# Four engine orders of a feed-forward call planned anew, with one product and seven subtractions moved

### What is the reference?

```python
def _L0_ffn_ref(x, gate_q, gate_absmax, up_q, up_absmax, down_q, down_absmax):
    Wg = dequant_nf4(gate_q, gate_absmax, (M, HD))   # M = 1792, HD = 512
    Wu = dequant_nf4(up_q, up_absmax, (M, HD))
    Wd = dequant_nf4(down_q, down_absmax, (HD, M))   # NF4_CODE[q] * absmax, blocks of 64
    g = jnp.einsum('bsh,mh->bsm', x, Wg)
    u = jnp.einsum('bsh,mh->bsm', x, Wu)
    h = jax.nn.silu(g) * u
    return jnp.einsum('bsm,hm->bsh', h, Wd)

x = x + 0.5 * _L0_ffn_ref(_layernorm(x), ...)
x = x + _L0_attn_ref(_layernorm(x), ...)             # 32 heads, causal
x = x + 0.5 * _L0_ffn_ref(_layernorm(x), ...)
```

### What does the change do?

The four strings that give the order of the items in the first call are replaced. GpSimd's `sum` item, which made the difference and then the product with the scales, becomes two items, `sum` and `mul`. The low parts of the first half's activations (`hlo`, 128x1024) are computed by VectorE instead of GpSimd. TensorE's `angles` item (the transposes of the rotary tables) and ScalarE's copy of it move to the end of their strings. What each item computes is the same.

```diff
--- before.py
+++ after.py
@@ -274,51 +274,57 @@
 
         FFN_ORDER = {
             "pe": """
-                xturn:0 xturn:1 xturn:2 xturn:3 turn:0 xturn:4 gate:0.0.0 gate:0.0.1 xturn:5 xturn:6 xturn:7 turn:1 gate:0.1.0
-                gate:0.1.1 gate:1.0.0 gate:1.0.1 gate:1.1.0 turn:2 gate:1.1.1 gate:2.0.0 gate:2.0.1 gate:2.1.0 turn:3 gate:2.1.1
-                gate:3.0.0 gate:3.0.1 turn:4 gate:3.1.0 gate:3.1.1 gate:4.0.0 turn:5 gate:4.0.1 gate:4.1.0 gate:4.1.1 turn:6
-                gate:5.0.0 gate:5.0.1 gate:5.1.0 turn:7 gate:5.1.1 gate:6.0.0 gate:6.0.1 turn:8 gate:6.1.0 gate:6.1.1 gate:7.0.0
-                turn:9 gate:7.0.1 gate:7.1.0 gate:7.1.1 turn:10 gate:8.0.0 gate:8.0.1 gate:8.1.0 turn:11 gate:8.1.1 gate:9.0.0
-                gate:9.0.1 turn:12 gate:9.1.0 gate:9.1.1 gate:10.0.0 turn:13 gate:10.0.1 gate:10.1.0 gate:10.1.1 turn:14 gate:11.0.0
-                gate:11.0.1 gate:11.1.0 turn:15 gate:11.1.1 gate:12.0.0 gate:12.0.1 gate:12.1.0 turn:16 gate:12.1.1 gate:13.0.0
-                gate:13.0.1 gate:13.1.0 gate:13.1.1 turn:17 down:0 down:1 turn:18 down:2 down:3 turn:19 down:4 angles:0 down:5 turn:20
-                down:6
+                xturn:0 xturn:1 xturn:2 turn:0 xturn:3 xturn:4 xturn:5 gate:0.0.0 xturn:6 xturn:7 gate:0.0.1 turn:1
+                gate:0.1.0 gate:0.1.1 gate:1.0.0 turn:2 gate:1.0.1 gate:1.1.0 gate:1.1.1 gate:2.0.0 turn:3 gate:2.0.1
+                gate:2.1.0 gate:2.1.1 turn:4 gate:3.0.0 gate:3.0.1 gate:3.1.0 gate:3.1.1 turn:5 gate:4.0.0 gate:4.0.1
+                gate:4.1.0 gate:4.1.1 turn:6 gate:5.0.0 gate:5.0.1 turn:7 gate:5.1.0 gate:5.1.1 gate:6.0.0 turn:8
+                gate:6.0.1 gate:6.1.0 gate:6.1.1 turn:9 gate:7.0.0 gate:7.0.1 gate:7.1.0 gate:7.1.1 turn:10 gate:8.0.0
+                gate:8.0.1 turn:11 gate:8.1.0 gate:8.1.1 gate:9.0.0 gate:9.0.1 turn:12 gate:9.1.0 gate:9.1.1 gate:10.0.0
+                turn:13 gate:10.0.1 gate:10.1.0 gate:10.1.1 turn:14 gate:11.0.0 gate:11.0.1 gate:11.1.0 turn:15
+                gate:11.1.1 gate:12.0.0 gate:12.0.1 gate:12.1.0 turn:16 gate:12.1.1 gate:13.0.0 gate:13.0.1 gate:13.1.0
+                gate:13.1.1 turn:17 down:0 down:1 down:2 turn:18 down:3 turn:19 down:4 turn:20 down:5 down:6 angles:0
             """,
             "act": """
-                A3:0 B1:0.0 A1:0.0 B3:0 B2:0 B4:0 A1:0.1 B4:1 B1:0.1 A1:1.0 A3:1 B1:1.0 B3:1 xn:0 xn:1 xn:2 xhi:0 xn:3 xhi:1 xhi:2
-                xhi:3 B2:1 hi:0 A1:1.1 xn:4 B1:1.1 xn:5 xn:6 xhi:4 xn:7 A1:2.0 B4:2 silu:0.0 A3:2 B1:2.0 B3:2 xhi:5 xhi:6 B2:2 A1:2.1
...
-                B3:18 B2:18 A1:18.1 B1:18.1 silu:13.1 B1:19.0 A1:19.0 hi:17 B3:19 A3:19 B2:19 B4:19 A1:19.1 hhi:2 B1:19.1 B1:20.0
-                A1:20.0 hhi:3 hi:18 A3:20 B3:20 B2:20 B4:20 hhi:4 A1:20.1 B1:20.1 hhi:5 hi:19 angles:0 hhi:6 hi:20
+                B1:0.0 A1:0.0 B3:0 B2:0 B4:0 A3:0 A1:0.1 B1:0.1 A3:1 A1:1.0 B2:1 B1:1.0 B4:1 B3:1 xn:0 xn:1 xn:2 xn:3
+                xhi:0 B1:1.1 xhi:1 hi:0 xhi:2 xhi:3 A1:1.1 xn:4 xn:5 B3:2 A1:2.0 xhi:4 xhi:5 B2:2 B1:2.0 xn:6 xn:7 B4:2
+                A1:2.1 A3:2 xhi:6 xhi:7 B1:2.1 B4:3 A1:3.0 silu:0.0 hi:1 B2:3 silu:0.1 B3:3 B1:3.0 A3:3 A1:3.1 B1:3.1 hi:2
...
+                A1:19.1 B3:19 B1:19.0 B2:19 A1:20.0 hhi:2 A3:19 B4:20 B1:19.1 hhi:3 B3:20 B1:20.0 B2:20 A1:20.1 hi:18
+                hhi:4 B1:20.1 A3:20 hi:19 hhi:5 hi:20 hhi:6 angles:0
             """,
             "dve": """
-                neg:0.0 pos:0.0 neg:0.1 stats:0 pos:0.1 stats:1 neg:1.0 xlo:0 xlo:1 xlo:2 xlo:3 pos:1.0 lo:0 neg:1.1 pos:1.1 xlo:4
-                neg:2.0 hid:0.0 xlo:5 xlo:6 pos:2.0 xlo:7 lo:1 neg:2.1 pos:2.1 neg:3.0 hid:0.1 pos:3.0 neg:3.1 pos:3.1 hid:1.0 neg:4.0
...
-                hid:12.0 pos:17.0 neg:17.1 lo:16 hid:12.1 pos:17.1 neg:18.0 hid:13.0 pos:18.0 neg:18.1 pos:18.1 hid:13.1 lo:17
-                neg:19.0 pos:19.0 neg:19.1 pos:19.1 lo:18 neg:20.0 pos:20.0 neg:20.1 pos:20.1 lo:19 lo:20
+                neg:0.0 pos:0.0 neg:0.1 stats:0 pos:0.1 stats:1 pos:1.0 neg:1.0 xlo:0 pos:1.1 xlo:1 lo:0 xlo:2 xlo:3
+                neg:1.1 xlo:4 neg:2.0 xlo:5 pos:2.0 neg:2.1 xlo:6 xlo:7 pos:2.1 hid:0.0 lo:1 neg:3.0 pos:3.0 hid:0.1
+                neg:3.1 pos:3.1 hid:1.0 lo:2 neg:4.0 pos:4.0 neg:4.1 pos:4.1 hid:1.1 neg:5.0 pos:5.0 neg:5.1 lo:3 hid:2.0
...
+                hid:13.1 neg:18.1 neg:19.0 lo:17 neg:19.1 pos:19.0 hlo:2 pos:19.1 hlo:3 neg:20.0 pos:20.0 neg:20.1 lo:18
+                hlo:4 pos:20.1 hlo:5 lo:19 hlo:6 lo:20
             """,
             "pool": """
-                shift:0 a2:0 shift:1 a2:1 pair:0 rstd:0 sum:0 rstd:1 shift:2 a2:2 pair:1 sum:1 shift:3 a2:3 pair:2 sum:2 shift:4 a2:4
...
-                sum:15 shift:17 a2:17 pair:16 sum:16 shift:18 a2:18 pair:17 hlo:0 sum:17 hlo:1 shift:19 pair:18 a2:19 sum:18 hlo:2
-                shift:20 pair:19 hlo:3 a2:20 sum:19 hlo:4 pair:20 hlo:5 sum:20 hlo:6
+                shift:0 a2:0 shift:1 a2:1 pair:0 rstd:0 sum:0 mul:0 rstd:1 shift:2 a2:2 pair:1 sum:1 mul:1 shift:3 a2:3
+                pair:2 sum:2 mul:2 shift:4 a2:4 pair:3 sum:3 shift:5 mul:3 a2:5 pair:4 sum:4 shift:6 mul:4 a2:6 pair:5
...
+                pair:17 shift:19 sum:17 a2:19 mul:17 pair:18 shift:20 sum:18 a2:20 pair:19 mul:18 sum:19 mul:19 pair:20
+                sum:20 mul:20
             """,
         }
 
@@ -702,18 +708,21 @@
                 pool.tensor_tensor(lines[:, line_slot("N", n), :], lines[:, line_slot("N", n), :], lines[:, line_slot("A3", n), :],
                                    ALU.add).then_inc(neg_whole, 1)
 
-            def scale_unit(n):
-
-                if MADE[n] < MT:
-                    shape, absmax = (2, E // NF4_BLOCK), absmax_gu[:, :, MADE[n]:MADE[n] + 1, :].rearrange("p a t b -> p a (t b)")
-                else:
-                    shape, absmax = (KT, 2 * P // NF4_BLOCK), absmax_d[:, :, 4 * (MADE[n] - MT):4 * (MADE[n] - MT) + 4]
+            def sum_unit(n):
+
                 pool.wait_ge(neg_whole, n + 1)
                 pool.wait_ge(pos_merged, POS_MERGES * (n + 1))
                 if n >= 2:
                     pool.wait_ge(w_turned, n - 1)
                 pool.tensor_tensor(w_scaled[n % 2][:, :], lines[:, line_slot("P", n), :], lines[:, line_slot("N", n), :],
                                    ALU.subtract).then_inc(summed, 1)
+
+            def multiply_unit(n):
+
+                if MADE[n] < MT:
+                    shape, absmax = (2, E // NF4_BLOCK), absmax_gu[:, :, MADE[n]:MADE[n] + 1, :].rearrange("p a t b -> p a (t b)")
+                else:
+                    shape, absmax = (KT, 2 * P // NF4_BLOCK), absmax_d[:, :, 4 * (MADE[n] - MT):4 * (MADE[n] - MT) + 4]
                 pool.wait_ge(summed, n + 1)
                 wv = w_scaled[n % 2][:, :].rearrange("p (a b n) -> p a b n", a=shape[0], b=shape[1])
                 pool.tensor_tensor(wv, wv, absmax.unsqueeze(3).broadcast_to([P, *shape, NF4_BLOCK]),
@@ -768,15 +777,14 @@
                         pool.tensor_copy(ident_f16[:, :], ident[:, :]).then_inc(const_set, 1)
                         pool.memset(all_ones[:, :], 1.0).then_inc(const_set, 1)
                 if kind == "sum":
+                    sum_unit(at_item[0])
+                if kind == "mul":
                     n = at_item[0]
                     if n == 0:
                         pool.wait_ge(first_loaded, 16 * FIRST_CONSTS)
                     if MADE[n] == MT:
                         pool.wait_ge(consts_loaded, 16 * CONSTS)
-                    scale_unit(n)
-                if kind == "hlo":
-                    j = at_item[0]
-                    hs_lo(pool, j + 1, j % 2, 0, DOWN[0][j], first_hs_ready)
+                    multiply_unit(n)
 
 
             inverse_deviation(0, ST)
@@ -1180,6 +1188,9 @@
                     norm_lo(0, at_item[0])
                 if kind == "lo":
                     split_lo(at_item[0])
+                if kind == "hlo":
+                    j = at_item[0]
+                    hs_lo(dve, j + 1, j % 2, 0, DOWN[0][j], first_hs_ready)
                 if kind == "hid":
                     hidden(half_unit(0, *at_item), at_item[1], *at_item)
             for p in range(DU):
```

More of the change, by code:

```diff
@@ L289, in macaron_block @@
-                xhi:3 B2:1 hi:0 A1:1.1 xn:4 B1:1.1 xn:5 xn:6 xhi:4 xn:7 A1:2.0 B4:2 silu:0.0 A3:2 B1:2.0 B3:2 xhi:5 xhi:6 B2:2 A1:2.1
-                xhi:7 hi:1 B4:3 B1:2.1 A1:3.0 silu:0.1 B1:3.0 B3:3 A3:3 B2:3 A1:3.1 silu:1.0 B1:3.1 B4:4 A1:4.0 B1:4.0 B3:4 silu:1.1
-                hi:2 A3:4 B2:4 A1:4.1 B4:5 silu:2.0 B1:4.1 A1:5.0 B1:5.0 A3:5 B3:5 silu:2.1 hi:3 B2:5 A1:5.1 B4:6 B1:5.1 silu:3.0
-                A1:6.0 B1:6.0 B3:6 hi:4 A3:6 B2:6 silu:3.1 A1:6.1 B4:7 B1:6.1 A1:7.0 silu:4.0 hi:5 B1:7.0 A3:7 B3:7 B2:7 A1:7.1
@@ L293, in macaron_block @@
[L293 to L296, removed]
@@ L297, in macaron_block @@
-                A3:14 B1:14.0 silu:9.1 B3:14 B2:14 A1:14.1 B4:15 silu:10.0 B1:14.1 hi:13 A1:15.0 B1:15.0 A3:15 B3:15 B2:15 silu:10.1
```

(52 more changed lines are left out.)

### Where does the old version spend its time?

One profiled execution on the slowest core, in us unless ns is written; L12 is line 12 of the kernel. 1 busy time (PEld: TensorE's weight loads), 2 busy tenths in 40 slices (PEclk: granted clock), 3 DMA queues, 4 the chain that ended last, 5 costly groups with the idle time before them and its releaser, 6 DMA issues.

```text
span 891.2 us, 13288 instructions
## 1 busy us (share of the span) xinstructions
PE 821.2 (92%) x4876; PEld 582.3 (65%) x4876; DVE 538.9 (60%) x871; ACT 444.6 (50%) x585; POOL 343.6 (39%) x392
## 2 busy tenths in 40 slices
PE   0799998999989999898999999998899999999998
PEld 0578777877868778543443444432688888888886
DVE  5787888787635787965888888882471111112222
ACT  6876778776615332324687787879221111111110
POOL 5787888879931175610344453222110000000000
PEclk9899999999999999966999999999999999999999
DMA  7334334343438121313101110000202222224555
GB/s 193 125 141 140 144 142 165 149 160 119 189 131 301 47 71 54 102 37 96 29 11 37 38 38 23 16 3 1 95 1 95 95 95 98 96 100 151 200 198 195
DMA packets 38538, 91.85 MB, mean 103 GB/s; under 512 B 12478, under 2 KB 21438, under 8 KB 31308
## 3 DMA queue, kind: packets, MB, share of 16 engines
q1 hardware_dynamic: 38460, 91.01, 30.1%
q10 hardware_dynamic: 16, 0.01, 0.0%
HBM read 62.29 MB, written 28.45 MB: 102 GB/s over the span
## 4 chain that ended last, share of the span: by engine, by line
PE 61%; DVE 17%; ACT 8%; issue 7%; POOL 6%; DMA 1%; SPq 0%; DVEq 0%; POOLq 0%; ACTq 0%
PE ps L1417 7%; PE ps L1418 7%; PE ps L1419 7%; PE ps L1649 6%; DVE maxima L1244 6%; PE ps L1572 5%; PE ps L1437 4%; PE ps L1439 4%; PE ps L1438 4%; PE ps L1631 3%; ACT lines L891 3%; DVE ps L1100 2%; DVE ps L1096 2%; POOL w_scaled L715 2%; ACT probs L1022 1%
## 5 line engine op out<-in xcount | busy, mean ns | idle before, releaser
L1244 DVE TENSOR_REDUCE maxima<-ps 128x1 f32<-128x512 f32 (+3 forms) x320 | 183.3, 630 | 33.1 <-PE ps L1578 24.3
L1022 ACT ACTIVATE probs<-ps,qk_unscale 128x1024 f32<-128x1024 f32 (+1 forms) x192 | 164.5, 898 | 67.9 <-PE ps L1631 66.2
L1417 PE MATMUL ps<-xT_hi,wT 128*128 128x512 f32 x448 | 179.2, 400 | 9.7 <-DVE wT L1108 7.4
L1418 PE MATMUL ps<-xT_hi,wT 128*128 128x512 f32 x448 | 177.0, 395 | 0.0
L1419 PE MATMUL ps<-xT_lo,wT 128*128 128x512 f32 x448 | 177.0, 395 | 0.0
L1115 DVE TENSOR_TENSOR hid<-silu_g,ps 128x512 f32<-128x512 f32 (+1 forms) x56 | 38.3, 685 | 132.2 <-PE ps L1419 131.5
L1572 PE MATMUL ps<-stack_k,stack_q 48*128 48x512 f16 (+3 forms) x384 | 106.3, 344 | 6.2 <-DVE maxima L1244 4.7
L845 POOL TENSOR_SCALAR_AFFINE_SELECT probs<-probs 128x256 f32<-128x256 f32 x128 | 52.2, 409 | 153.3 <-ACT probs L1022 153.3
L1417 PEld LDWEIGHTS ps<-xT_hi,wT 128*128 128x128 f32 x448 | 85.7, 191 | 29.6 <-DVE wT L1108 10.1
L1419 PEld LDWEIGHTS ps<-xT_lo,wT 128*128 128x128 f32 x448 | 85.7, 191 | 18.4
L904 ACT ACTIVATE silu_g<-ps 128x512 f32<-128x512 f32 x56 | 33.0, 592 | 129.3 <-PE ps L1419 129.2
(11 more groups left out here) (138 smaller groups left out, 1376.0 us busy)
## 6 DMA issues: line engine op xcount, KB each, us to landing
wT<-weights_split SPq DMA_DIRECT2D x35, 1024.0 KB, 4.8
weights_split<-wT SPq DMA_DIRECT2D x21, 1024.0 KB, 3.9
codes<-in_L_ffn_gate_q SPq DMA_DIRECT2D x14, 256.0 KB, 3.0
codes<-in_L_ffn_up_q SPq DMA_DIRECT2D x14, 256.0 KB, 3.3
codes<-in_L_ffn_down_q SPq DMA_DIRECT2D x14, 256.0 KB, 3.0
raw_w<-in_L_attn_qkv_w SPq DMA_DIRECT2D x4, 768.0 KB, 6.0
stack_q<-qk_rows SPq DMA_DIRECT2D x42, 64.0 KB
stack_k<-qk_rows SPq DMA_DIRECT2D x42, 64.0 KB
```

Of the source, the lines that this page charges most:

```text
L1022: act.activation(probs[step % 3][pair][:, :, c:HALF], ps[:, 2 * pair:2 * pair + 2, c:HALF], ACT.Exp, scale=qk_unscale[:, 1:2]).then_inc(ex ...
L1244: dve.tensor_reduce(maxima[:, c // BANK, st, heads[0]:heads[-1] + 1:2], ps[:, side_bank(item), 0:len(heads) * width].rearrange("p (j n) -> ...
L1417: pe.matmul(bank, w[0], xT_hi[:, kt, cols], start=kt == 0, stop=False)
L1418: pe.matmul(bank, w[1], xT_hi[:, kt, cols], start=False, stop=False)
```

### What were the times without the change?

| | |
|---|---|
| median of 3 runs | 892.52 us (888.47 to 892.65) |
| profiled execution | 892.93 us, span 891.2 us |
| mean granted TensorE clock | 0.975 |
| busy, TensorE matmul | 821.2 us (92%) |
| busy, VectorE | 538.9 us (60%) |
| busy, ScalarE | 444.6 us (50%) |
| busy, GpSimd | 343.6 us (39%) |

### What was predicted before the run?

The prediction took TensorE to bound the first feed-forward call once started. Its terms, -2.3 - 3.5 + 1.5 = -4.3 us, plus perhaps 1 us of granted clock regained, led to 887.5 us, range 879 to 895 us.

### Faster or slower?

Change in run time: -1.5%.

| | before | changed |
|---|---|---|
| median | 892.59 us (888.47 to 896.09, 4 runs) | 878.50 us (877.73 to 880.94, 4 runs) |
| profiled execution | 892.93 us, span 891.2 us | 877.73 us, span 875.8 us |
| mean granted TensorE clock | 0.975 | 0.977 |

The ratio is 0.9849, with a 95% interval of 0.9802 to 0.9895: 14 us faster.

A forecast was written before the change was run, and what follows sets the result against it.

The forecast's parts named there:

- TensorE is the bound once it has started: First feed-forward call: matmul rows follow one another almost without gap; TensorE idles only 6.1, 2.7 and 3.4 us in three stretches.
- Earlier transposings hide half of 7.4 us, 3.5 us, and perhaps 1 us of clock comes back: Gate items: turning units 2 to 9 over earlier hides about 3.5 us of low-part waits; perhaps 1 us of granted clock returns.
- the rival that the prediction named: Earlier turns find weights not yet scaled and stop TensorE: 1 us at each of eight, about 897 us; slower by over 0.5%: 0.12.
- The last low part hidden under the down item before it, 2.3 us saved; the angles even: Unit 20 turned over ahead of down:5 saves about 2.3 us; angles behind down:6 save 1.0 us, ScalarE's copy costs about 1.0.
- The last units are not later, although TensorE comes sooner: Near the end, seven low parts moved free GpSimd of 16.8 us and add 8.6 us to VectorE; last units come no later.
- The first gate starts 1.5 us later, since a whole positive merge stands ahead of the first low part: At the start, a whole positive merge ahead of the first unit's low part delays the first gate by about 1.5 us.
- What follows moves with it: Behind the summed change of -4.3 us, the remaining work is serial on TensorE and shifts by the same amount.

### Why was the prediction right in direction and a third of the size?

The change replaces the orders in which four engines take their items in the first feed-forward call, takes GpSimd's product of weights and scales as an item of its own, and moves seven low parts of the activations from GpSimd to VectorE. The kernel became 14 us faster, 892.59 to 878.50 us, where 887.5 was predicted, with a range of 879 to 895: the median fell 0.5 us below it.

**The main cause.** The gain is made while TensorE works the gate and up products, up to its first down item. In the kernel before, this stretch took 198.7 us from TensorE's first instruction on, of which it waited 15.0 us, half of them (7.4 us) for the low part of a weight unit that was only just being made. The engines that make the weights were not full either (VectorE busy 162.7 us, GpSimd 164.6, ScalarE 148.2): they waited for each other in the order of their items. In the changed kernel the same stretch took 180.8 us with 3.8 us of waiting, and nearly the same work of the making engines (162.4, 158.5 and 145.2 us) fits into the shorter time. The low part of a gate unit was ready 0.1 us before its first use in seven of the 14 units before, and 1.3 to 8.5 us ahead in units 0 to 11 of the changed kernel. TensorE's first down item starts 17.5 us earlier (219.24 to 201.76 us). What does this is the new orders of TensorE, ScalarE and VectorE taken together: with GpSimd's old order put back under them the stretch was only 0.6 us longer (881.9 us in all). The new orders of all four used only for the first units, up to about 95 us, gave 5.7 us at the first down item (887.8 us in all), used only for the later units 6.4 us (889.4 us). Which single exchange of items matters within the three strings was not found.

**"TensorE is the bound once it has started": this step failed.** It was read from matmuls that follow each other closely and from idle time of a few microseconds for each stretch. The chain of waits from 95 to 220 us says otherwise: in the kernel before, the gate matmuls are 16% of it (5.8, 5.3 and 5.3), and lines, merges, sums and splits are most of the rest, with 19.4% "issue", in which nothing that the profile shows was waited for. In the changed kernel the gate matmuls are 78% and the transposes 7.5%. TensorE was busy 92% of the gate stretch before and was still paced by others.

**"Earlier transposings hide half of 7.4 us, 3.5 us, and perhaps 1 us of clock comes back": the right place, far too small.** The items moved are those of units 2 to 5, 7 to 9 and 11. The 7.4 us for low parts is one row of TensorE's waits. Before the first down item the kernel before had these further ones (from 20 to 219.2 us; 0.9 us for an activation, right ahead of that item, comes on top):

```profile
PE ps L1461 <- ACT first_xn L926: 22.9, 2, 20.5
PE ps L1417 <- issue: 2.1, 1, 2.1
PE ps L1461 <- DVE xT_lo L1157: 1.1, 1, 1.1
PE ps L1395 <- POOL w_scaled L719: 1.1, 1, 1.1
```

Without the 20.5 us before its very first instruction all of them make 15.0 us. In the changed kernel 3.8 us are left, 3.6 of them for `first_xn` (24.6, with 21.0 before the first instruction): 11.2 us gained. The same 848 matmuls and transposes also kept TensorE busy for less time, 177.0 instead of 183.7 us: 6.7 us gained, and more than half of it is granted clock. These are, as windows of the kernel before, its two stalls of 2.7 us, each with the stretch behind it (busy times of TensorE, its weight loads, VectorE, ScalarE, GpSimd; then granted clock, DMA share, GB/s), and two of the matmuls behind the first stall:

```profile
110.36:113.04 2.68, 0.00 (x0) 0.00 (x0) 2.58 (x4) 1.26 (x3) 2.60 (x2) 1.00 0.01 3
113.84:117.49 3.65, 3.65 (x11) 2.84 (x10) 2.83 (x5) 2.10 (x3) 3.49 (x3) 0.53 0.69 285
151.27:153.96 2.69, 0.00 (x1) 0.00 (x0) 2.58 (x4) 2.16 (x4) 2.61 (x2) 1.00 0.01 5
153.96:158.30 4.34, 4.34 (x12) 3.47 (x13) 3.53 (x6) 2.90 (x4) 4.18 (x3) 0.62 0.61 242
```

```profile
114.12 0.63 PE L1418 MATMUL ps<-xT_hi,wT 128*128 128x512 f32 x1
114.55 0.63 PE L1419 MATMUL ps<-xT_lo,wT 128*128 128x512 f32 x1
```

About 1 us after work resumed (1.1 and 1.0 us) the matmuls begin 0.43 us apart instead of 0.23, which is the lower level of 1.2 GHz. By the granted clock this costs 3.65 x 0.47 = 1.7 us and 4.34 x 0.38 = 1.6 us, so a stall of 2.7 us cost about 4.4. The Trainium skill (TensorE: Matmul & The Clock Gate, "What's actually happening") says that the throttled state is the default and that activity releases it. These two stretches agree: the clock fell after 2.7 us without a matmul and was back under matmuls that followed each other without a gap. In the changed kernel the granted clock is 1.00 from 45 to 200 us. At the start both kernels have a stretch at the lower clock, but 13 gate matmuls of the kernel before fall into it and 7 of the changed one. In all, 28 gate matmuls are followed by the next one 0.43 us later before, and 7 after: 21 times 0.20 us, 4.2 of the 6.7 us. The other 2.5 us of busy time, in the transposes and the first matmuls behind waits, were not followed further. So 11.2 and 6.7 us gained and 0.4 us lost at the start (first transpose at 20.95 us instead of 20.55) make the 17.5 us.

**Moving the transposings is not by itself what helps.** Four of them moved one gate item ahead in the kernel before, and nothing else, took 895.3 us (ratio 1.0026): the wait for low parts fell from 7.4 to 3.5 us and that for scaled weights rose from 1.1 to 5.5. That is the rival that the prediction named, a transposing that finds its weights not ready, and it is real; the changed kernel has no such wait in its gate stretch. The other way round, with TensorE's old order under the new orders of the others, the kernel took 907.5 us, 1.7% more than before: ScalarE stood 33.5 us in 13 waits in front of a split whose transposing came later than its order supposed, with the lines of a later unit behind it. ScalarE's and VectorE's new orders alone, with the low parts on VectorE, took 906.1 us with the same wait (29.9 us in 11 waits); GpSimd's alone took 895.6 us.

**"The last low part hidden under the down item before it, 2.3 us saved; the angles even": the first half came, the second failed, together worth nothing.** The waits of 2.4 us ahead of the last down item and of 1.0 us ahead of the angles' transposes are gone. But these transposes now stand behind that item, ScalarE copies them first (244.29 us) and only then splits the activations of the second half, and VectorE's low part follows at 245.65 us:

```profile
244.29 0.38 ACT L950 ACTIVATE cos_sin_T<-ps 128x256 f32<-128x256 f32 x1 [9.18 <-PE ps L1493]
245.65 1.23 DVE L510 TENSOR_TENSOR hs<-hid,hs 128x1024 fp32r<-128x1024 f32 x1 [8.14 <-ACT hs L917]
```

TensorE waits 2.8 us for it, where only 1.0 us was allowed for the angles, and 0.9 us more for a weight copy from memory. From the first down item to the last down matmul it took 84.9 us before (219.24 to 304.09) and 85.2 us after.

**"The last units are not later, although TensorE comes sooner": right, and worth more than it sounded.** With the seven low parts back on GpSimd the changed kernel took 884.4 us (ratio to the kernel before 0.9903, 0.9887 to 0.9920, against 0.9849, 0.9802 to 0.9895). Its gate stretch is as short, its down stretch 5 us longer. The move shortens nothing in the gate stretch; it keeps what that stretch earned. What the move alone would do to the kernel before was not run.

**"The first gate starts 1.5 us later, since a whole positive merge stands ahead of the first low part": the size about right, by luck, and the reason wrong.** It starts at 30.45 us instead of 29.29, 1.2 us later. But VectorE begins the low part of the first weight unit at 26.90 us, earlier than before (28.02). What holds TensorE is the normalized activations: it waits for them until 28.86 us (27.98 before), and its new order then puts two sets of their transposes, not one, ahead of the first gate item.

```profile
28.86 1.94 PE L1472 MATMUL ps<-ident,first_xn 128*128 128x128 f32 x8 [3.65 <-ACT first_xn L934]
```

**"What follows moves with it": nearly.** The profiled spans differ by 15.4 us, the ends of the down products by 17.1. Of the 1.7 us lost behind them the cause stays open. One difference is the clock: in the changed kernel it is 0.66 from 590 to 595 us, against 1.00 before in a window placed 15 us later (605 to 610 us).

### What carries over to other kernels?

When several engines that take their work in order feed one another, judge the bound by the chain of waits of the stretch, not by the busy share of the engine at its end. Then change orders that lean on each other together. Here ScalarE's and VectorE's new orders without TensorE's cost 13 us, four of TensorE's items or GpSimd's order alone cost about 2 to 3 us, and TensorE's old order under the new ones of the others cost 29 us (907.5 against 878.5), though all of them together gained 14. Not every order belongs to such a set: GpSimd's old one under the new ones of the others cost about 3 us. And when the consumer comes sooner, look at what its next stretch will then want: moving 16.8 us of low parts off GpSimd was needed to keep 5 us of the gain.

### What did the runs show of the hardware that was not expected?

A low part of the activations, which reads two tensors of the on-chip memory, takes 1.22 us on VectorE, but in the changed kernel one took 2.46. These are VectorE and GpSimd around it:

```profile
214.02 1.90 POOL L728 TENSOR_TENSOR w_scaled<-w_scaled,absmax_d 128x1024 f32<-128x1024 f32 x1
214.54 2.46 DVE L510 TENSOR_TENSOR hs<-hid,hs 128x1024 fp32r<-128x1024 f32 x1
215.88 3.38 POOL L717 TENSOR_TENSOR w_scaled<-lines 128x1024 f32<-128x1024 f32 x1
```

VectorE's instruction ends 1.1 us after GpSimd's first one has ended at 215.92, and GpSimd's next, 2.40 us elsewhere, takes 3.38: counted from the end of VectorE's at 217.00 it takes 2.26. So VectorE's instruction took 1.2 us longer and GpSimd's 1.0 us, which reads as if the two took turns. The Trainium skill (SBUF — State Buffer, "Who interferes with whom") says that a VectorE instruction with two inputs in this memory contends with GpSimd instructions that read it; these rows agree. The mean of the 14 low parts on VectorE from 20 to 300 us is 1385 ns, against 1225 ns for the seven before, so they cost VectorE about 2.2 us more in all.

The clock did not fall after every stall. In the kernel before it fell after both stalls of 2.7 us, but the changed kernel's wait of 2.8 us at 244.3 us is followed by a granted clock of 1.00 up to 267 us.
